# A decoder layer: attention results turned by VectorE block transposes, value biases folded into the result biases, another order of events

**Profiler page.** How to read it: one execution, slowest core, us unless ns; L and a number is a source line. 1 busy time by engine, 2 the same in 40 slices (tenths; PEclk the granted TensorE clock), 3 DMA queues, 4 the chain that set the end, 5 groups by cost and what they waited for, 6 DMA issues and landing times.

```text
span 999.0 us, 19236 instructions
## 1 busy us (share of the span) xinstructions
PE 959.5 (96%) x5996; PEld 572.1 (57%) x5997; DVE 564.4 (56%) x957; ACT 585.3 (59%) x1208; POOL 340.9 (34%) x466
## 2 busy tenths in 40 slices
PE   7799899999999999999999999998998999999995
PEld 4456534533445554434544244323897989999974
DVE  3637577788667678777686877761431122222226
ACT  3375456676766567777667756787333444444542
POOL 4465954243504543315245036121331111111115
PEclk9999999999999999999999999999999999999998
DMA  7633443002302301302614113011121343425216
GB/s 218 157 92 92 112 123 96 22 2 75 107 2 75 85 22 44 90 8 70 194 45 147 34 41 99 1 47 36 37 91 53 117 126 107 116 74 176 64 50 218
DMA packets 93756, 84.06 MB, mean 84 GB/s; under 512 B 37622, under 2 KB 87286, under 8 KB 93558
## 3 DMA queue, kind: packets, MB, share of 16 engines
q1 hardware_dynamic: 85564, 63.93, 23.4%
q0 software_dynamic: 5504, 17.34, 5.2%
q10 hardware_dynamic: 2624, 1.97, 0.7%
HBM read 38.63 MB, written 12.63 MB: 51 GB/s over the span
## 4 chain that ended last, share of the span: by engine, by line
PE 83%; DMA 5%; POOL 3%; DVE 2%; SPq 2%; issue 2%; ACT 1%; DVEq 0%; POOLq 0%; ACTq 0%
PE o_bank L915 15%; PE a_bank L898 15%; PE v_slot L870 11%; PE v_slot L1394 11%; PE a_bank L1388 8%; PE a_bank L838 6%; PE a_bank L853 3%; PE v_slot L874 3%; PE v_slot L937 3%; PE o_bank L1388 3%; PE a_bank L818 1%; PE v_slot L875 1%; PE v_slot L923 1%; DMA w_ca_wv<-in_ca_wv 1%; DVE max_q L1101 1%
## 5 line engine op out<-in xcount | busy, mean ns | idle before, releaser
L1101 DVE TENSOR_REDUCE max_q<-v_slot 128x1 f32<-128x1024 f32 (+3 forms) x352 | 399.2, 1172 | 99.5 <-PE v_slot L870 66.3
L1041 ACT ACTIVATE probs<-a_bank 128x512 f32<-128x512 f32 (+1 forms) x688 | 361.9, 588 | 113.0 <-PE a_bank L898 109.0
L898 PE MATMUL a_bank<-q_stack_cross,k_stack_cross 99*128 99x512 bf16 x512 | 164.0, 381 | 0.4 <-ACT probs L1041 0.2
L1400 ACT ACTIVATE hidden<-a_bank,b 128x128 f32<-128x128 f32 x216 | 79.4, 368 | 143.8 <-PE a_bank L1388 129.9
L870 PE MATMUL v_slot<-k_stack_cross,q_stack_cross 96*128 96x512 bf16 x512 | 149.0, 380 | 2.0 <-DMA q_stack_cross<-parts 2.0
L1394 PE MATMUL v_slot<-stack_or_weights,hidden 128*128 128x256 f32 x576 | 130.6, 380 | 4.2 <-DVE y_row L1441 2.9
L915 PE MATMUL o_bank<-probs,v_cross 128*32 128x512 f32 x1024 | 130.3, 602 | 0.0
L1394 PEld LDWEIGHTS v_slot<-stack_or_weights,hidden 128*128 128x128 f32 x576 | 106.8, 190 | 17.7 <-DVE y_row L1441 3.3
L1388 PE MATMUL a_bank<-x_col,stack_or_weights 128*128 128x128 f32 x864 | 109.8, 277 | 2.2 <-DVEq L1681 2.2
L1388 PEld LDWEIGHTS a_bank<-x_col,stack_or_weights 128*128 128x128 f32 x864 | 106.0, 194 | 4.3 <-issue 2.6
L898 PEld LDWEIGHTS a_bank<-q_stack_cross,k_stack_cross 99*128 99x128 bf16 x512 | 44.4, 97 | 111.6 <-ACT probs L1041 67.9
(11 more groups left out here) (210 smaller groups left out, 1087.4 us busy)
## 6 DMA issues: line engine op xcount, KB each, us to landing
k_stack_cross<-parts SPq DMA_DIRECT2D x96, 128.0 KB, 2.4
stack_or_weights<-in_e_w SPq DMA_DIRECT2D x12, 1024.0 KB, 6.3
stack_or_weights<-parts SPq DMA_DIRECT2D x91, 128.0 KB, 2.4
q_stack_cross<-parts SPq DMA_DIRECT2D x48, 128.0 KB, 2.4
inputs<-in_ctxT POOLq DMA_DIRECT2D x4, 1024.0 KB, 7.2
stack_or_weights<-in_e_w SPq DMA_DIRECT2D x8, 512.0 KB, 4.7
x_slots<-slots_in SPq DMA_DIRECT2D x116, 32.0 KB
y_got<-token_out SPq DMA_DIRECT2D x11, 256.0 KB, 8.2
```

Of the source, the lines that this page charges most:

```text
L898: last = nc.tensor.matmul(bank[:, i * cols:(i + 1) * cols], lhs, q_stack[kind][0:KM, G * u + j, q0:S], start=True, stop=True)
L1041: nc.scalar.activation(probs[tile % PB][:, js[0]:js[-1] + 1, q0:S], a_bank[at % AS][:, 0:len(js) * (S - q0)].rearrange("p (j t) -> p j t", ...
L1101: nc.vector.tensor_reduce(most, rows, X, ALU.max, negate=True).then_inc(v_free, 1)
L1400: nc.scalar.activation(hidden[:, f, :], h_bank[f % HB][:, 0:P], ACT.Gelu, bias=b1[:, bass.ds(e * FC + f, 1)]).then_inc(flow.gelu_done, 1)
```

**Old kernel.**

- time, median of 3 runs: 998.57 us (998.35 to 1003.05)
- the profiled execution: 1001.21 us, span 999.0 us
- busy PE / PEld: 959.5 (96%) / 572.1 us (57%)
- busy DVE / ACT / POOL: 564.4 (56%) / 585.3 (59%) / 340.9 us (34%)
- mean granted TensorE clock: 0.992 of full speed
- chain that ended last: PE 83%, DMA 5%, POOL 3%, DVE 2%, queue of SP 2%, issue 2%, ACT 1%

**Reference program.**

```python
def _attn(q_in, k_in, v_in, wq, bq, wk, bk, wv, bv, wo, bo, causal):
    Q = (q_in @ wq + bq).reshape(Bq, Sq, H, HD)      # K and V likewise
    scores = jnp.einsum('bqhd,bkhd->bhqk', Q, Kp) / jnp.sqrt(jnp.float32(HD))
    ...
    a = jax.nn.softmax(scores, axis=-1)
    o = jnp.einsum('bhqk,bkhd->bqhd', a, V).reshape(Bq, Sq, Dm)
    return o @ wo + bo
...
x = _layernorm(x + _attn(x, x, x, sa_..., True), ln1_g, ln1_b)
x = _layernorm(x + _attn(x, encoder_output, encoder_output, ca_..., False), ln2_g, ln2_b)
x = _layernorm(x + _moe(x, router_w, router_b, e_w1, e_b1, e_w2, e_b2), ln3_g, ln3_b)
```

**Change tried.**

- The four TensorE transposes of a unit's result and ScalarE's copy ahead of them go: VectorE reads `o_bank` with one transpose of 32 x 32 blocks, of 128 x 512 numbers, into `o_tr` in SBUF ("o_out" is now VectorE's). It then takes the reciprocals and multiplies into `o_n`, in SBUF.
- The eight TensorE transposes and two ScalarE copies of "att_turn" go: VectorE turns `o_n` by two block transposes of 128 x 512 into `o_t`. The rows of wo, and the value biases, are put in the order of heads that this leaves, on the host.
- The value biases are not added in each attention. Once, in the beginning, ScalarE spreads them over rows, TensorE multiplies them by wo (four matmuls) and VectorE adds the product to the result biases.
- `STEPS` is another list. The turns no longer take slots of `v_slot` and `a_bank`.
- In the experts, VectorE puts the results of a tile away ahead of its copy of the next row but one; at the switch from the early tiles to the others TensorE raises two counters itself that VectorE and ScalarE raised.

```diff
-                elif k == "o_turn":                         # TensorE
-                    n = ev[1]
-                    slot = v_next(ev)
-                    pe.wait_ge(o_out, n + 1)
-                    for q in range(QT):
-                        last = nc.tensor.transpose(slot[:, q * P:(q + 1) * P], o_sb[n % 2][:, q * P:(q + 1) * P], ident[:, :])
-                    last.then_inc(v_full, 1)
-                elif k == "att_turn":
-                    b, kind = ev[1:]
-                    pe.wait_ge(v_free, NO.v["o_turn", UNIT_NO[b, kind, UNITS - 1]] + 1)
-                    transpose_y(kind, NO.a[ev])
+                elif k == "value_biases":
+                    slot = v_next(ev)
+                    ...
+                    for i, wname in enumerate(("sa_wo", "ca_wo")):
+                        for kk in range(DC):
+                            last = nc.tensor.matmul(slot[:, i * D:(i + 1) * D], bias_rows[:, i, kk, :], w[wname][:, kk, :], start=(kk == 0), stop=(kk == DC - 1))
...
-                elif k == "o_out":                          # ScalarE
-                    ...
-                    nc.scalar.activation(o_sb[n % 2][:, :], o_bank[:, :], ACT.Identity).then_inc(o_out, 1)
-                elif k == "att_turn":
-                    other_biases()
-                    to_o_t(NO.a[ev], "ca_bv" if ev[2] else "sa_bv")
...
+                elif k == "o_out":                          # VectorE
+                    n = ev[1]
+                    if n >= 2:
+                        dve.wait_ge(o_done, NO.o[n - 2] + 1)
+                    dve.wait_ge(pv_done, NO.last_pv(b, kind, u) + 1)
+                    nc.vector.transpose(o_tr[n % 2][:, :], o_bank[:, :]).then_inc(o_out, 1)
                 elif k == "o_turn":
-                    heads = v_slot[NO.v[ev] % VS][:, 0:S].rearrange("p (q h e) -> p q h e", q=QT, e=2 * HD)
-                    nc.vector.reciprocal(recip[:, :, :], heads[:, :, :, HD]).then_inc(recip_done, 1)
-                    ...
+                    heads = o_tr[n % 2][:, :].rearrange("p (n e) -> p n e", e=BLOCK)
+                    nc.vector.reciprocal(recip[n % 2][:, :], heads[:, :, HD]).then_inc(recip_done, 1)
+                    recips += 1
+                    dve.wait_ge(recip_done, recips)
+                    half = u % 2
+                    nc.vector.tensor_tensor(o_n[kind][:, u // 2, :].rearrange("p (n e) -> p n e", e=BLOCK)[:, :, half * HD:(half + 1) * HD],
+                                            heads[:, :, 0:HD], recip[n % 2][:, :].unsqueeze(2).to_broadcast([P, S // BLOCK, HD]),
+                                            ALU.mult).then_inc(o_done, 1)
+                elif k == "att_turn":
+                    ...
+                    for ch in range(DC):
+                        nc.vector.transpose(o_t[:, ch, :], o_n[kind][:, ch, :]).then_inc(turned, 1)
...
         def finish_tile(dve, flow, e, g):
             turn_next(dve, flow, g)
+            keep_results(dve, flow, e, g)
             copy_row(dve, flow, g + 2)
-            keep_results(dve, flow, e, g)
...
             pe.wait_ge(early.xcol_ready, early_count(pe) + 1)
-            pe.sem_inc(passed, 1)
+            pe.sem_inc(main.xcol_ready, 1)
+            pe.wait_ge(early.gelu_done, early_count(pe) * FC + HB)
+            pe.sem_inc(main.gelu_done, HB)
```

More of the change, by code:

```diff
@@ L38 @@
 SPLITS = 10
+BLOCK = 32
 AHEAD_ROWS = 4
@@ L119 @@
[L119 to L122, removed]
+    "aaaavmmmmmmammmmmrmmaeeemmermemeewmeemeemwweewaeemmeemeemeeerwwwwmeemeemaeaemvoeoereekwwekmmeeememeemwweemoeeewwmmwwrmom"
@@ new lines @@
+    "aasmsesevmeeemasammeemmvmmsmeeewreeseammemmerwmeemeemwwkeommemwmeemwmeeemwrwemeemaemmamemewmeeemwmeemswweemmreemmwmeemem"
+    "okwweommeeemvweememeamemeweemmeeoammeewememeamemeeweremeemewwswemememeermwmemeamsemeewememeeewsweeememewemeemeewmeeemeww"
+    "esemeemeweeemmewmeeemosmeemreewwweoemmeemeemeewemeemeremeswemmemaewrememewweemmekememweemmeewmemoeeewmmeeewemmekeewmemoe"
+    "meemeewememeeemrewweeemmeemwmeemeewwemeeemewemeemeoamemamemwreemeemweoemeemewwweemmeememreevmemeeemewwweeemmemsememwweeo"
@@ new lines @@
+    "memcveememrkeemwwmkeemocvcemmeavesmemeewemeecwwweeemmememaemseerememewwwmseemeamemeeewemeemveaememeswmeeemewwwemeeemweme"
+    "remweeememcemoeeceememecwweeemmesememeemwwweemomeemeeweememeeewermeeemweemmeeewweememkmemewweeemmeewrmemeekoeocsemewweem"
+    "meeememeemeemeewwrwmeemeemeeweememeewwwemeeemeweemeemewemeemeewowemeemeeweermeemvmeeemewwwmeemoeemrseemwememoeevceememww"
+    "woemeeemkeemweemeeceecemksvmmeevemmeewwcwememeemeeseremcmeemeewememeewsweemmewevmeemewoeeememewwememeeewwmeeesceememmeew"
@@ L123 @@
+    "eeermemewweemmesmkmemkeemmweemsememwmeeemeweeeweemoememreewememeeeweeememwemeemeewememeeeweemeemweemmeeeweemmeoewwwemmee"
+    "emvcrmemeeewweemeemveememkcesmoevmemekmemewmeeememewwwememeeememrvememewmeemeewemeemewememeweeemmeweceemmeeweemeeceeecww"
+    "memeeememreewecemmeeeweeemmewweemmeeeweemeemweememwemeemcmeeecemerceweeeweecewoeeeweeeweeeeeeeoweeeweeeweeeweeeweeeweeww"
     "oocccccc")
@@ L194, in in_order @@
     order = spread
-    for step, behind in ((("result_biases",), ("norm_turn", B - 1, 0)), (("weights",), ("score", len(UNIT_LIST) - 1, ET - 1, score_groups(1, ET - 1)[-1], True)), (("pads",), ("choose", B - 2)), (("first_row",), ("att_turn", B - 1, 1)), (("experts", 0), ("norm", B - 1, 1)), (("experts", 1), ("route", B - 1)),
+    for step, behind in ((("value_biases",), ("rows_in", len(LATE))), (("result_biases",), ("norm_turn", B - 1, 0)), (("weights",), ("score", len(UNIT_LIST) - 1, ET - 1, score_groups(1, ET - 1)[-1], True)), (("pads",), ("choose", B - 2)), (("first_row",), ("att_turn", B - 1, 1)), (("experts", 0), ("norm", B - 1, 1)), (("experts", 1), ("route", B - 1)),
                          (("rank",), ("experts", 1)), (("experts", 2), ("rank",))):
@@ L211, in __init__ @@
         self.v, self.a, self.split, self.pv, self.tile, self.ln, self.masks = {}, {}, {}, {}, {}, {}, {}
+        self.o, self.turned, self.read_before = {}, {}, {}
         v = a = 0
+        reader = None
         for ev in ORDER:
             k = ev[0]
-            if k in ("max", "max_rows", "o_turn", "out", "route", "place"):
+            if k in ("max", "max_rows", "out", "route", "place", "value_biases"):
                 self.v[ev] = v
@@ L220, in __init__ @@
                 a += 1
-            elif k in ("att_turn", "norm_turn"):
+            elif k == "norm_turn":
                 self.a[ev] = a
                 a += DC
+            elif k == "o_turn":
+                self.o[ev[1]] = len(self.o)
+            elif k == "att_turn":
+                self.turned[ev[1:]] = len(self.turned) + 1
+                self.read_before[ev[1:]] = reader
+            if k in ("out", "route") or k == "split" and ev[2] >= 8:
+                reader = ev
             if k == "split":
@@ L323, in decoder_layer @@
         o_out = sem("o_out")
+        o_done = sem("o_done")
         recip_done = sem("recip_done")
+        turned = sem("turned")
+        rows_made = sem("rows_made")
         stats_done, mean_ready, eps_added, rstd_ready = sem("stats_done"), sem("mean_ready"), sem("eps_added"), sem("rstd_ready")
@@ L381, in decoder_layer @@
         probs = [sba(f"probs{i}", [P, G, S]) for i in range(PB)]
-        o_sb = [sba(f"o_sb{i}", [P, S]) for i in range(2)]
+        o_tr = [sba(f"o_tr{i}", [P, S]) for i in range(2)]
         y = [y_self, y_cross]
@@ L387, in decoder_layer @@
         max_t = [sba(f"max_t{i}", [PARTS * G * QT, P], BF16) for i in range(2)]
-        recip = sba("recip", [P, QT, G])
+        recip = [sba(f"recip{i}", [P, S // BLOCK]) for i in range(2)]
+        o_n = [t[:, :, :].rearrange("p q d -> p (q d)").rearrange("p (c n) -> p c n", c=DC) for t in y]
+        bias_rows = y_cross[:, :, :].rearrange("p q d -> p (q d)").rearrange("p (k c t) -> p k c t", k=2, c=DC)[:, :, :, 0:P]
         def by_head(v):
@@ L882, in attention_tensor @@
                                         ident_b[:, :]).then_inc(v_full, 1)
+                elif k == "value_biases":
+                    slot = v_next(ev)
+                    pe.wait_ge(rows_made, 2 * DC)
+                    pe.wait_ge(const_in, 16 * N_LOADS)
+                    for i, wname in enumerate(("sa_wo", "ca_wo")):
+                        for kk in range(DC):
+                            last = nc.tensor.matmul(slot[:, i * D:(i + 1) * D], bias_rows[:, i, kk, :], w[wname][:, kk, :], start=(kk == 0), stop=(kk == DC - 1))
+                    last.then_inc(v_full, 1)
                 elif k == "score":
@@ L917, in attention_tensor @@
                     last.then_inc(pv_done, 1)
-                elif k == "o_turn":
-                    n = ev[1]
-                    slot = v_next(ev)
-                    pe.wait_ge(o_out, n + 1)
-                    for q in range(QT):
-                        last = nc.tensor.transpose(slot[:, q * P:(q + 1) * P], o_sb[n % 2][:, q * P:(q + 1) * P], ident[:, :])
-                    last.then_inc(v_full, 1)
```

(59 more changed lines are left out.)

14 lines of the change are left out of this document (1 added, 13 removed).

**Effect.** Faster: a run takes 1.5% less time than it did.

The changed kernel takes 984.06 us (median of 4 runs, 982.48 to 985.06) against 998.46 us before: a ratio of 0.9846, 95% interval 0.9823 to 0.9870, about 15 us faster. A second measurement of it, on another chip, gave 984.62 us and 0.9840 (0.9817 to 0.9863). The profiled execution took 985.06 us, with a span of 983.3 us.

What follows compares the result with a forecast made beforehand. TensorE was taken to bound the attentions. The sum was 998.6 - 21.1 (transposes) + 1 (bias) - 2.5 (experts) + 4 (VectorE waits) = 980 us, less about 2 for the new order: 978 us, range 967 to 990.

Steps and rivals of the forecast that it cites:

- 21.1 us of its transposes: Attentions: 32 units at 0.44 us and 8 attentions at 0.88 us of transposes leave TensorE, coming off nearly in full.
- idle time at the start: First 200 us: the new order of events can win back some of TensorE's idle time, 2 us or so.
- VectorE's share: VectorE over some 650 us: 48 added block transposes at 0.85 us, 41 us, raise it from 74% to about 83%.
- new waits on it: Attentions: TensorE waits for VectorE to free the result bank and read the two maxima slots, 4 us added.
- The loss at the bank: 32 unit boundaries: transposes queue behind maxima, TensorE waits about 1.2 us each, 38 us; kernel 1012 us; slower given 0.06.
- The bias product: Beginning of the kernel: the four bias matmuls give back under 1 us, once; entered in the sum as 1 us.
- the last turns: End of the attentions: counted like all others, 0.44 us per unit's result and 0.88 us per attention's turn.
- The mend among the experts: Experts: putting results away ahead of the row copy saves, together with the switch's mend, 2 to 3 us.
- the mended switch: Switch from early tiles to the others: no saving of its own, part of the joint 2 to 3 us.
- the prediction's terms for the attentions: Up to the experts: 21.1 us off for transposes, 1 on for bias, 4 on for waits, about 2 off for order.

**Why the prediction was right, and what it mis-sized.**

**The main cause: transposes taken off the engine that sets the pace, with an order of events fitted to it.** The prediction was 978 us (967 to 990), since TensorE is busy throughout the attentions and 21.1 us of its transposes go. The kernel took 984.06 us, 14 to 15 us less than before. That these transposes are on the path is shown from two sides. With the units' TensorE transposes doubled the old kernel took 13.8 us more (14.7 by the ratio), for 14 us of TensorE work. With three quarters of them left out, so that most results are stale, its attentions ended 7.7 us sooner (the last weighing of values at 682.2 instead of 689.9 us), for 10.6 us. But the gain comes only together with the order of events: the new turns on the old list took 1003.09 us against 1000.86 of the kernel before beside them, and gained nothing.

**The new order is not a gain of its own; it is what lets the other gain through.** The prediction gave it 2 us for idle time at the start, and TensorE's waits in the first 200 us did fall by 3.8 us, from 17.4 to 13.6. What it had not foreseen is that the turns' 21.1 us hang on it. The old turns on the new list took 1023.2 us. All four corners, each but the first with the kernel before measured beside it: 998.5 (old, old), 1023.2 against 1000.0 (old turns, new list), 1003.1 against 1000.9 (new turns, old list), 984.1 against 998.5 us (new, new). Counting operations would have given the old turns on the new list no change, and the new turns on the old list the whole gain. This dependence was missed, not only mis-sized.

**VectorE's share was about right.** The prediction put VectorE at 83% and took off 4 us for new waits on it. Its own terms, 41 us of transposes over 650 on top of 74%, give 80%; it came to 79% from 300 to 400 us. The waits of TensorE's weight loads for the two slots of the maxima grew from 15.9 to 24.9 us, but that overstates the loss, since the product before is still under way in a part of them; from the products' starts I estimate 2 to 3 us lost there. That VectorE is not free all the same shows when its transposes out of the bank are made twice: 22.9 us more of its time cost 9 to 11 us. An engine with a fifth of its time free is no free engine when only two slots lie between it and TensorE.

**The loss at the bank, the strongest case for a slower kernel, did not come.** It was put at 1.2 us for each of 32 units; the weight loads waited 0.8 us for the bank in the whole attentions.

**The bias product cost more than its work.** Under 1 us was predicted. TensorE waited 2.3 us ahead of it, and then took 3.4 us for it at the lower clock, 5.7 us in all. With unread products put into that wait, the clock stayed up and the same product took 1.8 us. In that kernel the rest of the wait, 0.27 us, is for ScalarE's rows.

**At the very end of the attentions nothing was gained.** The 21.1 us count the last turns too. Before, the chain from the last weighing to the last result product had two turns on TensorE and waits of 0.46, 0.94 and 0.92 us; now TensorE waits 4.41 us in one piece, since the chain is all VectorE's: the last of the routing weights' steps to 678.3 us, the reading, the division, two transposes. From the start of the last weighing to that product it was 5.2 us and is 5.0. Work moved off a busy engine is no relief where that engine has nothing else to do.

**The clock was not foreseen.** New idle stretches of 3.7, 2.3 and 4.4 us of TensorE have stretches at the lower of the clock's two levels at their ends; all low stretches add up to 27.3 us, against 10.2 before. With unread products fitted into the three idle stretches these three low stretches were gone, the mean clock rose from 0.983 to 0.994 and the kernel took 981.83 instead of 984.62 us. The Trainium skill (TensorE: Matmul & The Clock Gate, Why this matters for your kernels) warns of longer idle gaps between bursts of products for this reason. The stretches of 3.7 and 4.4 us agree with that. But the clock also fell behind the one of 2.3 us, and in the kernel before it stayed up behind one of 3.0 us (45.6 to 48.6 us): the length of the gap alone does not tell.

**The mend among the experts was sized nearly right:** 2 to 3 us were predicted for it and the mended switch together. With the mend alone the old kernel took 2.8 us less (0.6 to 5.1), and its experts' stage 3.9 us less. The wait at the switch is still there, 2.4 us where it was 2.2, so nothing shows that its mend gained.

The 6 us between forecast and time lie in the attentions: the experts gained 3.3 us, and the first product of the experts came 12.4 us sooner, where the prediction's terms for the attentions come to 18. The bias product is 4.7 us of the difference. The last turns, at 0.44 and 0.88 us and without a gain, are 1.3 us. The lower clock behind the idle stretches is 2.8 us, a part of them counted already at the bias product. Against that stand 1 to 2 us that VectorE cost less than allowed. How the terms overlap is open. What also stays open is which events of the old list hurt the new turns: the run with it shows more waits in many places, not one culprit.

**What to carry to other kernels.**

Moving work from the engine that sets the pace to one with slack pays only with the order of events fitted to the new durations: judge the pair, since each half alone can gain nothing or lose (here 0.2%, within the noise, and 2.3% slower). Look at the weight loads' waits, not at the products' busy time, to see whether the helper engine is late, but take them as an upper bound of what is lost. When the total moves for more than one reason, compare one stage: here the start of the last weighing, and the time from the first product of the experts to the end. After a change, look at the granted clock at every new idle stretch of TensorE; if the stretch can't be closed, filling it with unread products is worth a try, sized by a measured product and not by a transpose.

**What was not expected of the hardware.**

- A product of the unit matrix by itself, 128 x 128 in float32, takes 0.22 us from one to the next (38 in 8.68 us), a transpose of the same size 0.11 us (4 in 0.44 us). The trace has two TensorE instructions for each such product (76 for 38) and one for a transpose.
- The clock also fell where TensorE had not been idle: for 3.4 us between 512 and 521 us, in the changed kernel both times and in both kernels that differ from it only by unread products in its idle stretches. In the changed kernel that was from 516.4 us, behind the 16 small products for the router (513.0 to 514.9 us). They are not enough to bring it: with only the order of row copy and results among the experts changed back, the attentions are the same, and the clock stood at full speed from 69.7 to 680.6 us.
- VectorE's block transpose of 128 x 512 in float32 out of PSUM takes 0.71 us, and 0.69 us within SBUF: next to no price for reading PSUM.
